# A decoder layer on eight cores: the tail's constants made in five pieces at the ends of heads 4 to 8 instead of in one at the end of head 4

## The edit

The function `constants()` is cut into five functions. Each is called at the end of a head of its own, in the place where the whole was called: the high half of the memory at the end of head index 3, the low half at 4, the mask's values at 5, the penalties and the flag at 6, the router's operands and the last product at 7. The wait for the loads stays in front of the first. The mask's conversion no longer waits for itself; a wait stands in front of the penalties instead.

```diff
-            def constants():
+            def memory_high():
                 dve.wait_ge(small_loaded, 16 * NSMALL)
                 nc.vector.tensor_copy(mem_sp[:, HI], mem[:, :]).then_inc(mem_hi, 1)
+
+            def memory_low():
                 dve.wait_ge(mem_hi, 1)
                 mark(nc.vector.tensor_tensor(mem_sp[:, LO], mem[:, :], mem_sp[:, HI].bitcast(fp32), ALU.subtract))
-                link(nc.vector.tensor_copy(mask_f[:, :], mask_raw[:, :]))
+
+            def mask_values():
+                mark(nc.vector.tensor_copy(mask_f[:, :], mask_raw[:, :]))
+
+            def penalties():
+                join()
                 mark(nc.vector.tensor_scalar(pen[:, :], mask_f[:, :], 1.0, NEG, ALU.subtract, ALU.mult))
                 mark(nc.vector.tensor_reduce(valid[:, :], mask_f[:, :], AX.X, ALU.max))
 
+            def router_constants():
                 row = slice(RH, RH + 1)
                 mark(nc.vector.tensor_tensor(rw2T[row, :], rb2_b[row, :], gates_b[row, :], ALU.add))
                 mark(nc.vector.memset(hT[row, :], 1.0))
...
                 nc.vector.tensor_scalar(pen[:, :], pen[:, :], valid[:, :], None, ALU.mult).then_inc(consts_ready, 1)
 
+            constants = {CONST_HEAD: memory_high, CONST_HEAD + 1: memory_low, CONST_HEAD + 2: mask_values,
+                         CONST_HEAD + 3: penalties, CONST_HEAD + 4: router_constants}
...
                 add_queries(h, 3)
                 k_low(h + 1)
-                if h == CONST_HEAD:
-                    constants()
+                if h in constants:
+                    constants[h]()
```

## The program it belongs to

```python
x = x + attn(layernorm(x), w_qkv, w_o)        # 16 heads, softmax(q k^T / sqrt(128)), summed over the queries,
                                              # values = einsum('bhqk,bhkd->bhkd', probs, v)
x = x + xattn(layernorm(x), ctx, mask)        # where(mask, scores, -1e30), softmax, zero if nothing is valid
x = x + ffn(layernorm(x), W, bias, rw1, rb1, rw2, rb2, A, B, gates)
#   h = silu(feat @ rw1.T + rb1); logits = (h @ rw2.T + rb2)[:, :16] + gates
#   coeff = softmax over the top 2; out = x @ W.T + bias + sum over experts of coeff * (x A^T) B
```

## Baseline

| | |
|---|---|
| median of 3 runs | 226.82 us (226.04 to 253.4) |
| profiled execution, its own time | 225.75 us |
| its span, slowest core (all cores) | 224.2 us (223.0 to 224.2) |
| granted TensorE clock | 1.00 on cores 0 to 5, 0.99 on 6 and 7 |
| busy in the span | TensorE 216.5 us (97%), VectorE 144.6 (65%), GpSimd 137.9 (62%), ScalarE 121.6 (54%) |
| chain that ended last | TensorE 87%, VectorE 5%, issue 2%, ScalarE 2% |

### Profiler output for the unedited kernel

One profiled execution on the slowest core, in us unless ns is written; L12 is line 12 of the kernel. 1 busy time (PEld: TensorE's weight loads), 2 busy tenths in 40 slices (PEclk: granted clock), 3 DMA queues, 4 the chain that ended last, 5 costly groups with the idle time before them and its releaser, 6 DMA issues.

```text
span 224.2 us, 4345 instructions; the slowest of 8 cores (223.0 to 224.2 us)
## 1 busy us (share of the span) xinstructions
PE 216.5 (97%) x1114; PEld 182.2 (81%) x1114; DVE 144.6 (65%) x324; ACT 121.6 (54%) x275; POOL 137.9 (62%) x146
## 2 busy tenths in 40 slices
PE   7699999999999999999999999999999999998995
PEld 6488888888887888888888888888888888676894
DVE  1764866565798686756675757565757568468553
ACT  2446757474709675756575757575756455134300
POOL 1445496867567879797969686868696923010400
PEclk9999999999999999999999999999999999999987
DMA  5944405677818070615141425152410100000002
GB/s 130 279 153 143 143 14 121 203 200 202 233 38 239 4 187 16 174 43 150 47 142 47 143 52 136 46 147 49 138 45 4 43 7 0 0 3 0 3 3 94
DMA packets 7609, 21.42 MB, mean 96 GB/s; under 512 B 1632, under 2 KB 2016, under 8 KB 7456
## 3 DMA queue, kind: packets, MB, share of 16 engines
q1 hardware_dynamic: 7296, 21.13, 33.5%
q10 hardware_dynamic: 288, 0.00, 0.1%
HBM read 20.61 MB, written 0.52 MB: 94 GB/s over the span
## 4 chain that ended last, share of the span: by engine, by line
PE 87%; DVE 5%; issue 2%; ACT 2%; DMA 1%; POOL 1%; DVEq 0%; ACTq 0%; POOLq 0%
PE score_ps L458 19%; PE k_ps L429 6%; PE k_ps L430 6%; PE k_ps L431 6%; PE q_ps L430 6%; PE q_ps L429 6%; PE q_ps L431 6%; PE out_ps L429 3%; PE out_ps L430 3%; PE out_ps L431 3%; PE vc_ps L431 3%; PE vc_ps L430 3%; PE vc_ps L429 3%; DMA x_rows<-in_x 1%; PE k_ps L452 1%
## 5 line engine op out<-in xcount | busy, mean ns | idle before, releaser
L353 POOL TENSOR_TENSOR w_sp<-w_raw,w_sp 128x512 fp32r<-128x512 f32 x47 | 62.7, 1340 | 7.2 <-ACT w_sp L709 3.4
L886 DVE TENSOR_REDUCE negm<-score_ps 128x1 f32<-128x512 f32 x63 | 43.0, 690 | 34.1 <-PE score_ps L458 33.7
L743 ACT ACTIVATE E<-score_ps,negm 128x512 f32<-128x512 f32 x63 | 43.3, 690 | 28.2 <-DVE negm L886 28.1
L458 PE MATMUL score_ps<-qk 128*128 128x512 f32 x189 | 48.6, 392 | 0.4 <-ACT E L743 0.4
L458 PEld LDWEIGHTS score_ps<-qk 128*128 128x128 f32 x189 | 34.3, 188 | 7.4 <-issue 1.0
L905 DVE SCALAR_TENSOR_TENSOR acc<-E,rz,acc 128x256 f32<-128x256 f32 x45 | 27.8, 618 | 8.2 <-DVE rz L893 8.2
L709 ACT ACTIVATE w_sp<-w_raw 128x512 fp32r<-128x512 f32 x48 | 29.9, 624 | 3.8 <-DMA w_raw<-in_w_first 3.8
L350 POOL TENSOR_TENSOR acc_sp<-acc,ones 128x256 fp32r<-128x256 f32 x15 | 9.2, 615 | 27.4 <-DVE acc L905 27.4
L430 PE MATMUL q_ps<-xT,w_sp 128*128 128x512 f32 x60 | 23.5, 392 | 0.0
L429 PE MATMUL q_ps<-xT,w_sp 128*128 128x512 f32 x60 | 23.5, 392 | 0.0
L431 PE MATMUL q_ps<-xT,w_sp 128*128 128x512 f32 x60 | 23.4, 389 | 0.0
(11 more groups left out here) (212 smaller groups left out, 425.1 us busy)
## 6 DMA issues: line engine op xcount, KB each, us to landing
w_raw<-in_wqkv SPq DMA_DIRECT2D x15, 768.0 KB, 6.0
wo_raw<-in_wo SPq DMA_DIRECT2D x16, 256.0 KB, 2.8
x_rows<-in_x SPq DMA_DIRECT2D x4, 256.0 KB, 4.5
W_raw<-in_WT SPq DMA_DIRECT2D x1, 1024.0 KB, 8.6
w_raw<-in_w_first SPq DMA_DIRECT2D x3, 256.0 KB, 7.0
xaw_raw<-in_xaw SPq DMA_DIRECT2D x1, 640.0 KB, 6.5
BT_raw<-in_BT SPq DMA_DIRECT2D x1, 512.0 KB, 6.5
bias_b<-in_bias SPq DMA_DIRECT2D x1, 256.0 KB, 4.4
```

Source lines behind the costliest of these rows:

```text
L353: return nc.gpsimd.tensor_tensor(dst, src, hi.bitcast(fp32), ALU.subtract)
L458: return nc.tensor.matmul(score_bank(h, t)[:, :], qk[:, h % 2, 0, fq, t * P:(t + 1) * P], qk[:, h % 2, 1, fk, :], start=start, stop=stop)
L743: nc.scalar.activation(E[:, h % 2, t], score_bank(h, t)[:, :], ACT.Exp, bias=negm[:, h % 2, t:t + 1], accum_out=zsum[:, h % 2, t:t + 1])\
L886: nc.vector.tensor_reduce(negm[:, h % 2, t:t + 1], score_bank(h, t)[:, :], AX.X, ALU.max, negate=True).then_inc(max_ready, 1)
```

## Timing with the edit

Run time stayed within half a per cent, down by 0.32%.

| | before | after |
|---|---|---|
| median of 17 runs each | 226.04 us (225.09 to 253.4) | 225.40 us (224.46 to 225.75) |
| ratio of after to before | | 0.9968, 95% interval 0.9955 to 0.9981 |
| profiled execution: time, span of the slowest core | 225.75, 224.2 us | 225.54, 223.9 us |
| wait of TensorE on an exponential of the heads, on each of the eight cores | 0.4 us, once | none |

The kernel is 0.32% faster; the medians differ by 0.64 us. The spans of the two profiled executions differ by 0.3 us only, because each is of its slowest core.

The account below looks back on a forecast made before the run. The prediction took TensorE, busy for 97% of the span, to bound the middle heads of attention. About 0.65 us given back once and nothing added led from about 226.4 us to 225.8 us, expected between 225.0 and 227.0 us.

Parts of the forecast that it names:

- TensorE bounds this stretch, and about 0.65 us come back once: Middle heads of attention: TensorE is busy 97% of the span; spreading the constants gives back about 0.65 us once, 0.3%.
- Of the block of 5 us only the part past a limit costs time, all else is already hidden: Head following the constants: it loses 0.68 us, 0.39 us a plain wait; all else of VectorE's 5.07 us is hidden.
- The four later pieces take 0.9 to 1.4 us, and each fits in its idle gap: Ends of heads 5 to 8: pieces of 0.9 to 1.4 us should fit where VectorE stands idle for 1.43 us.
- The durations of the block's rows are VectorE's own and move with the operations: Constants on VectorE: never stated; the forecast sized the pieces with the mask's conversion at 1.28 us, the longest single operation.
- The rival: Four heads: pieces overrun gaps or slow GpSimd's splits; TensorE waits 1.2 us in all, about 227.0 us; no own chance given.

## Afterwards

### Why the prediction was right, and where a step of it was not

Main cause: one wait of TensorE is gone. Before, VectorE made all the constants in one block of 5.07 us at the end of the fourth head; the two row maxima behind it started 3.85 us after TensorE had begun that head's score tiles, the exponential of the first tile came late, and TensorE, which has three banks for score tiles, stood 0.39 us before the fourth. The stop cost it another 0.29 us that its rows show as no wait, and the head took 11.92 us. After, this head and every one behind it takes 11.24 us, and the wait is gone on all eight cores. That is 0.68 us, and the times say 0.64 us (226.04 to 225.40, ratio 0.9968, interval 0.9955 to 0.9981).

- **TensorE bounds this stretch, and about 0.65 us come back once: right.** The forecast was 225.8 us with a base of 226.4; measured were 225.40 us from 226.04, so the difference was met and the base was 0.4 us high.
- **Of the block of 5 us only the part past a limit costs time, all else is already hidden: right, and shown.** With only the last 1.0 us of the block moved one head on, and the other 4.1 us left in place, the kernel took 224.80 us against 225.46, ratio 0.996, as much as with five pieces. There is a limit, and six kernels bear it out. Where the maxima start so much later than the head's first score matmul, TensorE waits so long:

| kernel and head | maxima behind the scores | wait |
|---|---|---|
| five pieces, head behind the fifth | 110.37 - 108.70 = 1.67 us | 0 |
| block whole, GpSimd's two splits put behind it | 64.74 - 62.96 = 1.78 us | 0 |
| the last 1.0 us moved one head on | 65.99 - 63.14 = 2.85 us | 0 |
| before | 66.27 - 62.42 = 3.85 us | 0.39 us |
| block whole in five heads, second | 79.71 - 74.13 = 5.58 us | 2.13 us |
| block twice in a row | 68.93 - 62.23 = 6.70 us | 3.25 us |

  Every wait is the lag less 3.45 us, within 0.01; the other four waits of the kernel with five blocks are so too (lags of 3.84, 5.63, 5.67 and 5.58 us, waits of 0.39, 2.18, 2.22 and 2.13 us). The lag in an undisturbed head is 0.96 us (75.30 - 74.34 before), so a head hides 2.5 us of lateness beyond its idle gap. The block was 0.4 us past it. The 3.45 us can be read from the one trace before:

```profile
66.79 0.84 PE L458 MATMUL score_ps<-qk 128*128 128x512 f32 x3
68.02 0.93 PE L458 MATMUL score_ps<-qk 128*128 128x512 f32 x3 [0.39 <-ACT E L743]
```

  The third score tile ends at 67.63, which is 5.21 us after the head's first score matmul at 62.42; there the fourth is due. From the start of the maxima at 66.27 to the fourth tile at 68.02 it takes 1.75 us, for the first tile's maximum and exponential and the signals between the engines. The maxima can therefore start 5.21 - 1.75 = 3.46 us behind the scores before TensorE waits.
- **The four later pieces take 0.9 to 1.4 us, and each fits in its idle gap: wrong in its sizes.** They took 0.97, 0.48, 0.61 and 2.50 us; the first, put at 0.4, took 0.41. The mask's conversion, taken as 1.28 us of VectorE's work, is 0.18 us when GpSimd is idle. And the last piece did not fit: it ended 0.7 us after the next maxima were due, as its operation of 16 elements took 1.31 us beside GpSimd, where it had taken 0.17. It cost nothing because the lag of 1.67 us is under 3.45; that a small overrun would be caught before the fourth tile was foreseen, its size was not.
- **The durations of the block's rows are VectorE's own and move with the operations: assumed without saying so, and wrong.** Of the block's 5.07 us, at least 2.1 were waits for GpSimd. With the block left whole and GpSimd's two weight splits put behind it, the block took 3.01 us and the kernel 224.43 us against 225.46, ratio 0.995 (0.993 to 0.998): the same gain with nothing spread. So the lost 0.68 us had two conditions, a block put in one place and a collision there; taking away either is enough.
- **The rival, pieces that overrun or slow GpSimd's splits, with TensorE waiting in four heads, 1.2 us in all: its waits did not come, though parts of its mechanism did.** The last piece overran its gap, and a weight split of GpSimd that met the second piece took 1.74 us instead of 1.29; TensorE waited for neither. With the whole block in each of five heads the kernel took 237.15 us against 225.46, because each later block, beside three GpSimd splits, ran 6.1 us and cost 2.4 to 2.5 us, and some cores lost the clock as well. The pieces are far from that: their largest lag was 1.67 us. The price I had for the rival, 1.2 us, rested on nothing measured.

Inside the five-piece kernel the two, the spreading and the changed meeting with GpSimd, need not be told apart: the head that waited before has only 0.41 us of constants ahead of it, far below the limit either way.

### What to carry to other kernels

Here side work on an engine that is not the bottleneck was free up to a limit and cost one for one beyond it. Where that may be so, read the limit from the trace: how long after its start the bottleneck needs the next free bank, less the time that the chain to that bank takes (5.21 and 1.75 us here). Then cut off only what lies past it. Before work is moved by the durations of its rows, look at what the engine beside it was doing at those times: a short operation that ends when another engine's instruction ends was probably waiting, and its duration need not move with it.

### What the runs showed of the hardware

A short VectorE operation can last as long as the GpSimd instruction that it meets. Before, slowest core, GpSimd beside the block:

```profile
62.17 1.74 POOL L353 TENSOR_TENSOR w_sp<-w_raw,w_sp 128x512 fp32r<-128x512 f32 x1
63.87 1.30 POOL L353 TENSOR_TENSOR wo_sp<-wo_raw,wo_sp 128x512 fp32r<-128x512 f32 x1
```

The first ends at 63.91, and the mask's conversion, started at 62.68 with 1.28 us, ends at 63.96; the second ends at 65.17, and the penalties, started at 64.06 with 1.15 us, end at 65.21. With GpSimd's splits held back the two took 0.18 and 0.20 us. In the kernel after, the sum of 1x16 elements of the last piece ended at 109.18 after 1.31 us, and the GpSimd split beside it ran from 107.87 to 109.16. Reductions showed no such stretching: a pair of row maxima, which read PSUM, took 1.28 us with GpSimd idle (66.27 before) and 1.28 beside a GpSimd split (110.37 after), and the reduction of the mask took 0.21 us both with GpSimd held back and beside a split, with the block in five heads. The delay also goes the other way: GpSimd's split of the sums that met the start of the block took 0.96 us against a median of 0.74, and its weight split 1.74 against 1.30.

The Trainium skill, page "SBUF — State Buffer", section "Who interferes with whom", says that VectorE and GpSimd share one pair of SBUF ports, taken for a whole instruction by whichever started first, while the other is blocked; copies, casts and tensor-scalar operations can need it, as can a VectorE operation with two SBUF inputs against a GpSimd one that reads SBUF, and reductions do not. The ends above, within 0.05 us of each other, agree with that.

A stop of TensorE can cost more than its length. With the block made twice, two cores kept the granted clock at 1.00 through a wait of 3.25 us and ended at 225.9 and 226.0 us; six fell, one of them to 0.50 (1.2 GHz) in the 5 us behind the wait, and ended at 227.1 to 228.4 us. The same kernel and the same wait gave both. Shorter stops did it too: with the whole block in five heads, three cores kept 1.00 through all five waits, while five fell behind two of their waits of 2.1 to 2.2 us (on one of the five TensorE had no matmul from 79.3 to 81.4 us, and the clock was 0.50 from 83 to 85 us).
